# Cross attention scores on the two 64-row halves of TensorE, with the masked stage's value product behind the maximum chunks

### What is the reference?

```python
def _L3_xattn_ref(query, key, value, mask, Wq, bq, Wk, bk, Wv, bv, Wo, bo):
    ...
    Q, K, V = split_heads(query @ Wq.T + bq), split_heads(key @ Wk.T + bk), split_heads(value @ Wv.T + bv)
    attn = jnp.einsum('bhqd,bhkd->bhqk', Q, K) * hd ** (-0.5)      # hd = 8, 16 heads
    attn = jnp.where(mask == 0, jnp.float32(-1000000000.0), attn)  # layer 0 has no mask
    p = jax.nn.softmax(attn, axis=-1)
    out = jnp.einsum('bhqk,bhkd->bhqd', p, v)
    ...
    return out @ Wo.T + bo

x = x + _L0_xattn_ref(_layernorm(x), ctx_1024, ctx_1024, ...)      # unmasked
...
x = x + _L3_xattn_ref(_layernorm(x), ctx_1024, ctx_1024, mask, ...)  # masked
```

### Which lines change?

Queries and keys of the two heads of a pair are addressed as two separate 64-row tiles. The two zero-filled query buffers per parity become one without zeros, loaded once. A score product covers one head (256 columns) on rows 0 to 49 or 64 to 113, and the two heads of a pair write different banks; a maximum chunk uses 48 rows of one half, and successive chunks alternate between the halves. In the masked stage the mask products come first in a slot and open the accumulation, and the value product is issued behind all chunks of the slot, so that the mask product of the next slot follows it (in slots without a shared job). In the unmasked stage the value product stays before the last chunk.

```diff
 def chunk_place(c):
-    h, qt, j = c // (4 * QT), c // 4 % QT, c % 4
-    p, g = h // 2, h % 2
-    return h, qt, CSTEP * j, (p // HALF) * 16 + g * 8 + (p % HALF) * QT + qt, j
+    p, qt, j, g = c // (8 * QT), c // 8 % QT, c // 2 % 4, c % 2
+    return p, g, qt, CSTEP * j, (p // HALF) * 16 + g * 8 + (p % HALF) * QT + qt, j
...
-        QM = [sc.sb(f"QM{u}", [P, H, S], BF16) for u in range(2)]
-        QE = [sc.sb(f"QE{u}", [P, H, S], BF16) for u in range(2)]
+        Q = [sc.sb(f"Q{u}", [P, NPAIR, S], BF16) for u in range(2)]
...
-                    for dst in (QM[u], QE[u]):
-                        d = dst[rows, :, :].rearrange("r (p g) n -> r g p n", g=2)[:, g, pairs, :]
-                        sp.dma_start(d, q_src).then_inc(kq_loaded[u][half], 16)
+                    sp.dma_start(Q[u][rows, pairs, :], q_src).then_inc(kq_loaded[u][half], 16)
...
-            for t in QM + QE:
-                nc.gpsimd.memset(t[:, :, :].rearrange("p h q -> p (h q)").bitcast(F32), 0.0).then_inc(cleared, 1)
...
             def scores(s, slot):
                 wait(pe, exp_done, s.i * NSLOT + slot - 1)
+                if masked:
+                    for g in range(2):
+                        nc.tensor.matmul(sc_ps[slot % 2][0:rows, g, :].rearrange("p (e q) -> p e q", e=2),
+                                         R["identb"][0:rows, 0:rows],
+                                         MT[s.u][0:rows, t, :].unsqueeze(1).broadcast_to([rows, 2, S]),
+                                         start=True, stop=False, skip_group_check=True)
                 for e in range(2):
                     pair = 2 * quad + e
-                    out = sc_ps[slot % 2][0:rows, e, :]
-                    last = nc.tensor.matmul(out, K6[s.u][:, pair, t * P:t * P + rows],
-                                            QE[s.u][:, 2 * pair:2 * pair + 2, :].rearrange("p h q -> p (h q)"),
-                                            start=True, stop=not masked)
-                    if masked:
-                        last = nc.tensor.matmul(out.rearrange("p (h q) -> p h q", h=2), R["identb"][0:rows, 0:rows],
-                                                MT[s.u][0:rows, t, :].unsqueeze(1).broadcast_to([rows, 2, S]),
-                                                start=False, stop=True)
+                    for g in range(2):
+                        k = slice(64 * g, 64 * g + KROWS + 2)
+                        last = nc.tensor.matmul(sc_ps[slot % 2][0:rows, g, e * S:(e + 1) * S],
+                                                K6[s.u][k, pair, t * P:t * P + rows], Q[s.u][k, pair, :],
+                                                start=not masked, stop=True,
+                                                tile_position=(64 * g, 0), skip_group_check=True)
...
             def top_scores(s, c):
-                nc.tensor.matmul(mx_ps[c % 2][:, 0:CH], QM[1 - s.u][:, h, qt * P:(qt + 1) * P],
-                                 K6[1 - s.u][:, h // 2, at:at + CH], start=True, stop=True).then_inc(top_full, 1)
+                nc.tensor.matmul(mx_ps[c % 2][:, 0:CH], Q[1 - s.u][k, p, qt * P:(qt + 1) * P],
+                                 K6[1 - s.u][k, p, at:at + CH], start=True, stop=True,
+                                 tile_position=(64 * g, 0)).then_inc(top_full, 1)
...
-                        if n == len(chunks) - 1 and s.exp and slot:
+                        if n == len(chunks) - 1 and s.exp and slot and not masked:
                             product(s, slot - 1)
                         top_scores(s, c)
-                    if not chunks and s.exp and slot:
+                    if (masked or not chunks) and s.exp and slot:
                         product(s, slot - 1)
                     if s.shared(slot):
                         use_shared(s, slot, *s.shared(slot))
```

More of the change, by code:

```diff
@@ L497, in attention_stage @@
                 sc.sem(n) for n in ("mb_loaded", "mb_done", "mt_loaded", "mt_done"))
-        NDMA = 6
+        NDMA = 4
+        KROWS = HD * NTERM
         o_cleared = sc.sem("o_cleared")
@@ L501, in attention_stage @@
         ones_set = sc.sem("ones_set")
-        NCLEAR = 6
+        NCLEAR = 2
         block = sc.block()
@@ L516, in load_half @@
                 for g in range(2):
-                    rows = slice(64 * g, 64 * g + HD * NTERM)
+                    rows = slice(64 * g, 64 * g + KROWS)
                     k_src = ks[u].rearrange("(p g d) t n -> g (d t) p n", g=2, d=HD)[g]
@@ L533, in load_max @@
                 for g in range(2):
-                    row = 64 * g + HD * NTERM
-                    d = QE[u][row:row + 2, :, :].rearrange("r (p g) n -> r g p n", g=2)[:, g, pairs, :]
+                    row = 64 * g + KROWS
                     src = mrow[half].rearrange("a (g p q) n -> a g p (q n)", g=2, q=QT)[:, g]
-                    sp.dma_start(d, src).then_inc(m_loaded[half], 16)
+                    sp.dma_start(Q[u][row:row + 2, pairs, :], src).then_inc(m_loaded[half], 16)
             def emit(s):
@@ L684, in row_max @@
                 b = s.i + 1
-                h, qt, at, col, j = chunk_place(c)
+                _, _, qt, at, col, j = chunk_place(c)
                 wait(dve, top_full, b * NCH + c + 1)
@@ L792, in product @@
                     last = nc.tensor.matmul(o_ps[32 * k:32 * k + HD + 1, 0:S], V[s.u][0:rows, t, 4 * quad + k, :],
-                                            E[slot % 2][0:rows, k // 2, (k % 2) * S:(k % 2 + 1) * S],
+                                            E[slot % 2][0:rows, k % 2, (k // 2) * S:(k // 2 + 1) * S],
                                             start=(t == 0), stop=(t == KT - 1), tile_position=(0, 32 * k))
@@ L797, in top_scores @@
             def top_scores(s, c):
-                h, qt, at, _, _ = chunk_place(c)
+                p, g, qt, at, _, _ = chunk_place(c)
                 b = s.i + 1
+                k = slice(64 * g, 64 * g + KROWS)
                 wait(pe, top_done, b * NCH + c - 1)
-                nc.tensor.matmul(mx_ps[c % 2][:, 0:CH], QM[1 - s.u][:, h, qt * P:(qt + 1) * P],
-                                 K6[1 - s.u][:, h // 2, at:at + CH], start=True, stop=True).then_inc(top_full, 1)
+                nc.tensor.matmul(mx_ps[c % 2][:, 0:CH], Q[1 - s.u][k, p, qt * P:(qt + 1) * P],
+                                 K6[1 - s.u][k, p, at:at + CH], start=True, stop=True,
+                                 tile_position=(64 * g, 0)).then_inc(top_full, 1)
             def use_shared(s, slot, kind, n):
```

### What does the profiler show before the change?

One profiled execution on the slowest core, in us unless ns is written; L12 is line 12 of the kernel. 1 busy time (PEld: TensorE's weight loads), 2 busy tenths in 40 slices (PEclk: granted clock), 3 DMA queues, 4 the chain that ended last, 5 costly groups with the idle time before them and its releaser, 6 DMA issues. The chain is left out here.

```text
span 6931.9 us, 120036 instructions
## 1 busy us (share of the span) xinstructions
PE 5547.3 (80%) x38396; PEld 2952.2 (43%) x38920; DVE 3978.8 (57%) x11395; ACT 2897.4 (42%) x4016; POOL 1332.1 (19%) x856
## 2 busy tenths in 40 slices
PE   3999999997577739999986596625999989899966
PEld 1333333332344429888875364411333333333324
DVE  5877877784655544444442333136666666666638
ACT  1555655566233323333332243211544444444554
POOL 1101111010333310000005100234323232332202
PEclk7999999998677759999987797756999999999985
DMA  3333332330100033222213221225343333333200
GB/s 102 68 77 77 70 70 59 72 72 2 34 19 24 5 93 72 61 68 66 64 52 116 62 82 40 80 68 123 83 86 87 81 74 86 82 87 78 57 4 12
DMA packets 374690, 452.57 MB, mean 65 GB/s; under 512 B 32136, under 2 KB 296496, under 8 KB 374144
## 3 DMA queue, kind: packets, MB, share of 16 engines
q1 hardware_dynamic: 351376, 367.83, 23.5%
q0 software_dynamic: 22784, 77.70, 3.8%
HBM read 321.37 MB, written 124.05 MB: 64 GB/s over the span
## 5 line engine op out<-in xcount | busy, mean ns | idle before, releaser
L639 ACT ACTIVATE L_at_E<-L_at_sc 128x1024 f32<-128x1024 f32 (+1 forms) x1664 | 1702.6, 1024 | 1588.5 <-PE L_at_sc L780 983.3
L690 DVE CUSTOM_DVE_ANT_0 L_at_junk<-L_at_mx,L_at_MB 128x401 bf16<-128x401 f32 x2048 | 1140.5, 576 | 648.6 <-PE L_at_mx L801 603.4
L801 PE MATMUL L_at_mx<-L_at_K,L_at_QM 128*128 128x401 bf16 x4096 | 1331.7, 350 | 172.0 <-DMA L_at_QE<-L_qs 86.5
L695 DVE TENSOR_REDUCE L_at_mpart<-L_at_mx 128x1 f32<-128x401 f32 x2048 | 1122.0, 572 | 331.8 <-PE L_at_mx L801 309.0
L792 PE MATMUL L_at_o<-L_at_E,L_at_V 128*9 128x256 f32 x13312 | 1034.8, 383 | 40.2 <-DVE L_at_osb L706 34.3
L776 PE MATMUL L_at_sc<-L_at_QE,L_at_K 128*128 128x512 bf16 (+1 forms) x2931 | 1019.0, 384 | 53.1 <-issue 44.4
L801 PEld LDWEIGHTS L_at_mx<-L_at_K,L_at_QM 128*128 128x128 bf16 x4096 | 399.5, 98 | 1338.8 <-DVE L_at_mpart L695 560.5
L2774 PE MATMUL L_at_c_ps<-L_at_band,L_at_A 128*128 128x129 f32 x6144 | 748.7, 279 | 24.4 <-issue 23.0
L2774 PEld LDWEIGHTS L_at_c_ps<-L_at_band,L_at_A 128*128 128x128 f32 x6144 | 720.6, 195 | 47.5 <-issue 27.0
L780 PE MATMUL L_at_sc<-L_at_MT,identb 128*128 128x512 bf16 (+1 forms) x1664 | 638.6, 384 | 53.3 <-issue 43.3
L2927 DVE CUSTOM_DVE_ANT_0 L_at_E<-L_at_c_ps,L_at_neg 128x256 f32<-128x256 f32 x512 | 198.1, 422 | 497.2 <-PE L_at_c_ps L2774 496.9
(11 more groups left out here) (439 smaller groups left out, 6511.7 us busy)
## 6 DMA issues: line engine op xcount, KB each, us to landing
L_ks<-L_at_kpart SPq DMA_DIRECT2D x192, 400.2 KB, 4.2
L_at_K<-L_ks SPq DMA_DIRECT2D x128, 600.4 KB, 10.8
L_at_band<-L_taps SPq DMA_DIRECT2D x128, 390.0 KB, 3.4
L_at_ctx<-in_ctxT_dram SPq DMA_DIRECT2D x32, 800.5 KB
L_at_mask_in<-in_mask_dram POOLq DMA_DIRECT2D x32, 800.5 KB, 4.6
L_at_mask_in<-in_maskT_dram POOLq DMA_DIRECT2D x32, 768.0 KB, 9.7
L_hk_ctxT<-in_ctxT_dram SPq DMA_DIRECT2D x16, 800.5 KB, 4.4
L2a_at_ctxT<-in_ctxT_dram SPq DMA_DIRECT2D x16, 800.5 KB
```

The costliest lines, as they stand in the source:

```text
L639: nc.scalar.activation(E[slot % 2][0:rows, :, :], sc_ps[slot % 2][0:rows, :, :], ACT.Exp, scale=SCALE).then_inc(exp_done, 1)
L690: nc.vector.tensor_tensor_reduce(out=junk[:, c % 2, :], in0=mx_ps[c % 2][:, 0:CH], in1=MB[1 - s.u][:, qt, at:at + CH], scale=1.0, scalar=- ...
L695: nc.vector.reduce_max(mpart[:, col, j:j + 1], mx_ps[c % 2][:, 0:CH], AX.X).then_inc(top_done, 1)
L801: nc.tensor.matmul(mx_ps[c % 2][:, 0:CH], QM[1 - s.u][:, h, qt * P:(qt + 1) * P], K6[1 - s.u][:, h // 2, at:at + CH], start=True, stop=Tru ...
```

### How long did it take before?

| what | value |
|---|---|
| median of three runs | 6954.11 us (6930.24 to 6961.3) |
| span of the profiled execution | 6931.9 us |
| busy: TensorE products / weight loads | 5547.3 us (80%) / 2952.2 us (43%) |
| busy: VectorE / ScalarE / GpSimd | 3978.8 us (57%) / 2897.4 us (42%) / 1332.1 us (19%) |
| all score products (L776), busy | 1019.0 us |
| all mask products (L780), busy | 638.6 us |
| all maximum chunks on TensorE (L801), busy | 1331.7 us |
| all value products (L792), busy | 1034.8 us |
| 600 to 900 us, unmasked stage: TensorE / VectorE / ScalarE busy, granted clock | 272.50 / 228.46 / 175.08 us, 0.97 |
| 5500 to 5800 us, masked stage: the same | 276.73 / 197.96 / 141.67 us, 0.97 |

### What did the forecast say?

The prediction took neither engine as saturated and TensorE's issue order as setting the slot. Savings of 110 us (unmasked) and 165 us (masked) sum to 275 us: 6954 - 275 = about 6680 us, range 6510 to 6860 us.

### What happened to the run time?

Slower: a run takes 3.1% more time than it did.

The changed kernel takes 7160.44 us (median of four, 7150.01 to 7181.87) against 6953.41 us: a ratio of 1.0306, with a 95% interval of 1.0281 to 1.0332. It is slower by 207 us. The profiled execution spans 7148.4 us (6931.9 us before), and the mean granted clock of TensorE is 0.843 (0.874 before).

What follows compares the result with a forecast made beforehand.

Steps and rivals of the forecast that it cites:

- The step for the masked stage: Masked cross-attention stage: shorter score streams on TensorE's path save 0.20 us per slot, 165 us in all.
- the halved score stream: Scores in both stages: four 256-column products on overlapping halves replace two of 512 columns, 0.43 us becoming about 0.21 us.
- The step for the unmasked stage: Unmasked cross-attention stage: shorter score streams save 0.13 us per slot over 832 slots, 110 us in all.
- the 0.08 us that the prediction took off for waits on VectorE: Unmasked stage: only 0.13 of 0.21 us counted, because some slots already wait for VectorE's 572 ns maximum.
- The step that the two halves of the array overlap: Score products, both stages: 64-row halves run side by side, so 0.43 us becomes about 0.21 us.
- The slower case named in the prediction: Halves do not overlap, moved product adds some 0.1 us per masked slot, 83 us: about 7037 us; chance of slower 0.09.

### Why was the prediction wrong?

**The main cause.** In the masked stage the value product no longer stands between the chunks of a slot. A third chunk can be issued only when VectorE has emptied the buffer of the first, 1.17 us after the first was issued, before the change as after it. Before, the value product filled 0.55 us of that time; now TensorE stands idle, with the value product behind. At the full clock (TensorE's 2.4 GHz level) a three-chunk slot of the masked stage took 2.745 us instead of 2.216 us, 0.53 us more in 360 slots: 191 us. Moving the product alone, with all products on the whole array, cost 201 us (6942.4 to 7143.6 us), and a three-chunk slot went from 2.216 to 2.857 us. In the changed kernel putting the product back won 106 us of the 207 us (7160.4 to 7054.0 us).

The rest is that the 64-row products, kept without the move, were no gain: with them the kernel took 7054.0 us against 6942.4 us. Of the 98 us between the two profiled spans 39 lie in the unmasked stage and 50 in the masked one. Slots at the full clock took 1.640 instead of 1.727 us in the unmasked stage, and 2.132 us in the masked stage as before; but TensorE spent 350 instead of 47 us and 192 instead of 75 us at its lower level, 1.2 GHz. So most of what is left lies with the clock, as far as the traces show it.

**The step for the masked stage: 0.20 us saved in a slot, 165 us in all.** This step failed, twice over. The prediction saw that a third chunk would have nothing to hide VectorE's 576 ns behind, but set the loss equal to what overlapping chunks give. The loss is an idle TensorE of 0.66 us (product moved alone) to 0.83 us (changed kernel) in 360 of 832 slots. Overlapping chunks did give something: on two halves a pair of chunks takes 0.26 us up to the value product instead of 0.44 us on the whole array. Together with the scores this made the two-chunk slots 0.25 us shorter, 105 us in 420 slots, against the 191 us. The loss could have been estimated from the kernel before: there the value product, 0.55 us from its start to the next product, lies within the 1.17 us that a third chunk waits, so behind the chunks it adds about its own length.

And the halved score stream was put on TensorE's path without the price of its form: each change between 64-row and whole-array products showed about 0.1 us beyond the stream, and with the product in its old place a slot has two such changes more. There the masked slot took 2.132 us, exactly as before. When the mask products were given the 64-row form too, with the stream as long (and half of the mask left out, so for the time alone), the kernel went from 7054.0 to 6926.4 us; the step from mask to scores fell from 0.54 to 0.44 us, and chunk and mask products began to overlap. The prediction named these changes as added and gave them no price. They are a part of what the move bought, too: with the product next to the mask product, a two-chunk slot has one change less and its two chunks run side by side, and it takes 1.62 instead of 1.88 us.

The Trainium skill, page "TensorEngine Tiling (Array Packing)", section "Key Properties", says that a change of tiling mode drains TensorE. The traces agree that time is lost there: 0.54 us from mask to scores where 0.43 us of columns stream; whether a drain or a weight load that is no longer hidden takes it, no run shows.

**The step for the unmasked stage: 0.13 us saved in a slot, 110 us in all.** The mechanism was right and the size near: at the full clock a slot fell from 1.727 to 1.637 us, 0.09 x 832 = 75 us. The streams became 0.21 us shorter, so 0.12 us of that did not reach the slot; the 0.08 us that the prediction took off for waits on VectorE was worked out from no row. What was missed is the clock. TensorE spent 355 us of the stage at 1.2 GHz instead of 47 us, mostly in falls that no stop preceded. At the full-clock rate 827 slots and the 51 us of the five slots with long stops would take 827 x 1.637 + 51 = 1405 us, an estimate; measured were 1525 us. So some 120 us went to the clock, more than the shorter slot saved. That the lighter stream lets it fall is shown by streaming the unmasked scores twice: 94 us at the lower level; but the stage still took 1521 us. The Trainium skill, page "TensorE: Matmul & The Clock Gate", section "A second HAM failure mode: psum-queue depth-cycling", tells of a kernel in which small idle times between groups of products let the clock swing between its two levels. The trace agrees so far that 23 of the 28 falls in the unmasked stage had no stop of over 2 us in front of them; whether small idle times or the smaller amount streamed make them, no run separates.

**The step that the two halves of the array overlap.** Right: four 256-column products are followed by the next product after 0.23 us. The slower case named in the prediction (7037 us) rested on their not overlapping, so the kernel became slower by a mechanism other than that; only the 0.1 us that this case gave to the moved product pointed the right way, and that was too small.

What stays open: of the masked stage's 150 us, 81 us are the slots at full clock (191 - 105 - 5). When each slot is compared with the full-clock mean of its kind, slots that touch the lower level take some 39 us more than before and slots of over 6 us some 30 us more (estimates from the two traces). Why there are 14 such long slots instead of 10 is not shown. The 25 us by which the spans differ outside the two stages were not followed up. A mask sum on 64-row halves with both halves in both banks was not tried.

### What carries over to other kernels?

An independent product between two handshakes with another engine is not a loose piece: before it is moved, count for each kind of slot what TensorE can issue while a buffer is emptied, since slots with one chunk more can lose more than the others gain. When part of a slot goes to a smaller tile, price the changes of form as well as the stream, and give neighbouring products one form where that can be done. Where a stream is made lighter, read the granted clock by stage afterwards: a shorter slot at a lower clock may be no gain.

### What was not expected of the hardware?

The change of form has a price that is visible in the starts of products, about 0.1 us at the full clock: 0.54 us from whole-array mask products to 64-row scores for 0.43 us of streaming. It shows also between chunk and value product in the kernel before (0.27 us from the chunk at 5705.64 us to the value product at 5705.91 us for 0.17 us of streaming). When the mask products had the 64-row form too, a chunk and the mask products behind it started within 0.01 us of each other. And in the unmasked stage of the changed kernel the granted clock fell to the lower level, for 3 to 24 us at a time, in the middle of a steady flow, as at 974 us, where TensorE had been busy for 9.56 of the 10 us from 960 us; a value product then takes 1.04 us instead of 0.62 us. Executions of one and the same unmasked program spent 350, 355 and 517 us of that stage there.
